# A hybrid layer kernel: another order of time steps, softplus and conv taps in its mixer stage

## The edit

TensorE now issues `spread(q)` between the input and the gate projection of its step, except in the steps that begin a batch (s a multiple of 8), which are as before. ScalarE gets a new order in a step: first tap, decay, softplus and the layer norm's part, weight split, the tanh of gate and of silu, then the high part of the product, the high part of the time steps, and last the high part of the output weights. In steps that begin a batch, decay and softplus stand ahead of the first tap. VectorE does the three later taps ahead of drive and scan. No operation is added or dropped.

```diff
 TensorE
-                    def project_both(p, h=None):
+                    def project_both(p, q=None, h=None):
...
                         project(p, 0, bank[IN], ph["in_mm"])
+                        if q is not None:
+                            spread(q)
                         if h is not None:
                             time_steps(h)
...
-                        if q is not None:
-                            spread(q)
                         if p is not None:
-                            project_both(p, h)
-                        elif h is not None:
-                            time_steps(h)
+                            project_both(p, q, h)
+                        else:
+                            if q is not None:
+                                spread(q)
+                            if h is not None:
+                                time_steps(h)
 ScalarE
-                        if q is not None:
+                        if p is not None and p and p % MT == 0 and q is not None:
                             decay(q)
+                            softplus(h)
                         if p is not None:
                             first_tap(p)
+                        if p is None or p % MT or p == 0:
+                            if q is not None:
+                                decay(q)
+                            if h is not None:
+                                softplus(h)
+                        if h is not None and h % 2 == 0:
+                            layernorm_scalar(act, ph, h // 2)
                         if p is not None and p + 2 < MT:
                             split_high(p + 2)
-                        if q is not None:
-                            product_high(q)
-                            if q + 1 < NT:
-                                out_high(q + 1)
-                        if h is not None:
-                            softplus(h)
-                            if h % 2 == 0:
-                                layernorm_scalar(act, ph, h // 2)
-                            time_high(h)
                         if p is not None:
                             (tanh of gate, tanh of silu)
+                        if q is not None:
+                            product_high(q)
+                        if h is not None:
+                            time_high(h)
+                        if q is not None and q + 1 < NT:
+                            out_high(q + 1)
 VectorE
                             tokens_low(p // MT)
+                        if p is not None:
+                            later_taps(p)
                         if q is not None:
                             drive(q)
                             scan(q)
                         (finish, token_stats)
-                        if p is not None:
-                            later_taps(p)
                         if half_of(s) is not None:
                             time_step(half_of(s))
```

## What the kernel has to compute

```python
proj = h @ in_proj_w.T                      # h: layer-normalised x
gate = sigmoid(h @ gate_proj_w.T)
conv = conv_b
for k in range(4):
    conv = conv + xp[:, k:k + L, :] * conv_w[:, k]     # xp: proj padded by 3 in front
X = silu(conv).reshape(B, L, 16, 64)
dt = softplus(einsum('blhp,hp->blh', X, dt_w) + dt_b)
decay = exp(dt[..., None] * A);  drive = dt[..., None] * Bp * X
states = scan over time of  s = decay * s + drive
combined = (Cp * states + Dp * X).reshape(B, L, 1024) * gate
x = x + combined @ out_proj_w.T
```

## The kernel as it stood

| | before |
|---|---|
| median of 3 runs | 1864.77 us (1857.64 to 1865.78) |
| the profiled execution, its time / span | 1864.57 us / 1862.8 us |
| granted TensorE clock, mean of the span | 0.935 |
| busy share: PE, DVE, ACT, POOL | 84%, 61%, 44%, 16% |
| of 40 us from 1380 us on (mixer), PE, DVE, ACT, POOL busy | 32.7, 26.6, 20.5, 8.8 us |
| granted clock in these 40 us | 0.91 |

### One profiled run, no edit

How to read it: one execution, slowest core, us unless ns; L and a number is a source line. 1 busy time by engine, 2 the same in 40 slices (tenths; PEclk the granted TensorE clock), 3 DMA queues, 4 the chain that set the end, 5 groups by cost and what they waited for, 6 DMA issues and landing times. The chain is left out here.

```text
span 1862.8 us, 19421 instructions
## 1 busy us (share of the span) xinstructions
PE 1573.1 (84%) x6432; PEld 1007.1 (54%) x6432; DVE 1139.6 (61%) x2140; ACT 819.7 (44%) x1692; POOL 300.8 (16%) x219
## 2 busy tenths in 40 slices
PE   0147889989988989889799999888888885999998
PEld 0123333333333333333488888666666664788886
DVE  6946766766666677675245544566666665454443
ACT  3615666665666666666212121354444443212111
POOL 3621112110211121110001101332222222010110
PEclk9988879988899999989899999999999988999999
DMA  7674454445444544450420000100000000500000
GB/s 243 234 178 56 52 74 52 52 52 74 52 52 52 75 52 52 52 74 1 189 89 1 1 0 1 46 23 1 0 1 0 1 1 3 206 23 1 23 23 23
DMA packets 60947, 101.64 MB, mean 55 GB/s; under 512 B 5140, under 2 KB 26396, under 8 KB 60848
## 3 DMA queue, kind: packets, MB, share of 16 engines
q1 hardware_dynamic: 60848, 100.40, 26.4%
HBM read 48.59 MB, written 13.63 MB: 33 GB/s over the span
## 5 line engine op out<-in xcount | busy, mean ns | idle before, releaser
L1088 PE MATMUL bank<-ffn_nH,ffn_wf 128*128 128x512 f32 x768 | 301.9, 393 | 12.2 <-DMA ffn_wf<-ffn_q 12.2
L1088 PE MATMUL bank<-ffn_nL,ffn_wf 128*128 128x512 f32 x768 | 301.3, 392 | 0.0
L1147 ACT ACTIVATE ffn_h<-bank,col 128x512 f32<-128x512 f32 x96 | 66.3, 690 | 409.5 <-PE bank L1088 409.5
L1178 DVE SCALAR_TENSOR_TENSOR ffn_h<-bank,col,ffn_h 128x512 f32<-128x512 f32 x96 | 72.1, 751 | 273.2 <-PE bank L1088 273.2
L584 PE MATMUL bank<-att_Ds,att_Qs 96*128 96x512 f32 x256 | 169.5, 662 | 65.1 <-ACT bank L769 41.8
L944 DVE SCALAR_TENSOR_TENSOR att_E<-bank,att_nmax,att_E 128x512 f32<-128x512 f32 x256 | 190.2, 743 | 40.9 <-ACT att_E L764 40.5
L797 ACT ACTIVATE att_PT<-bank,coef 128x512 f32<-128x512 f32 x256 | 174.6, 684 | 52.3 <-PE bank L601 51.8
L764 ACT ACTIVATE att_E<-bank,att_nmax 128x512 f32<-128x512 f32 x256 | 174.8, 683 | 40.8 <-DVE att_nmax L871 40.8
L871 DVE TENSOR_REDUCE att_nmax<-bank 128x1 f32<-128x512 f32 x256 | 174.1, 680 | 29.7 <-PE bank L574 29.2
L1088 PEld LDWEIGHTS bank<-ffn_nH,ffn_wf 128*128 128x128 f32 x768 | 145.9, 190 | 43.4 <-DMA ffn_wf<-ffn_q 12.9
L1088 PEld LDWEIGHTS bank<-ffn_nL,ffn_wf 128*128 128x128 f32 x768 | 145.9, 190 | 30.5
(11 more groups left out here) (169 smaller groups left out, 2835.2 us busy)
## 6 DMA issues: line engine op xcount, KB each, us to landing
ffn_wf<-ffn_q SPq DMA_DIRECT2D x24, 768.0 KB, 12.2
att_Ks<-att_tmp SPq DMA_DIRECT2D x48, 256.0 KB, 10.2
att_Qs<-att_tmp SPq DMA_DIRECT2D x48, 256.0 KB, 5.8
att_Ds<-att_tmp SPq DMA_DIRECT2D x48, 256.0 KB, 14.6
ffn_q<-setup_q SPq DMA_DIRECT2D x12, 768.0 KB, 4.5
X<-x SPq DMA_DIRECT2D x8, 1024.0 KB, 15.9
out<-X SPq DMA_DIRECT2D x16, 256.0 KB, 2.0
setup_stage<-w_gate SPq DMA_DIRECT2D x12, 256.0 KB, 3.0
```

The lines of the kernel that those rows point to most:

```text
L1088: mm = pe.matmul(bank[2 * j + i % 2][:, :], w[:, k, :], part[:, k, :], start=(k == 0 and part is ph["nH"]), stop=(k == KT - 1 and part is ...
```

## Timing with the edit

New time over old: 0.9894, so faster.

| | before | changed |
|---|---|---|
| median of 9 runs each | 1861.58 us (1857.64 to 1869.55) | 1842.79 us (1836.31 to 1854.64) |
| changed / before | | 0.9894, 95% interval 0.9872 to 0.9916 |
| the profiled execution: time / span | 1864.57 / 1862.8 us | 1850.31 / 1848.5 us |
| granted TensorE clock, mean of the span | 0.935 | 0.934 |
| mixer, first input projection to last output projection matmul | 387.4 us | 365.7 us |

What follows compares the result with a forecast made beforehand. TensorE was taken to set the mixer's pace, its largest stall being the spread's wait for the time steps' low part. Terms -22 - 2 - 3 - 3 + 9 = -21 us, -23 with fewer slow-clock matmuls: 1842 us, range 1832 to 1853.

Steps and rivals of the forecast that it cites:

- the main cause: Mixer, ScalarE: softplus stands behind output weights' high part, which waits for the output projection; change starts softplus about 5 us earlier.
- The spread behind 12 matmuls: TensorE, mixer: spread moves behind 12 matmuls, those to the output's end taking about 2.8 us.
- the earlier low part: Mixer: with softplus starting earlier, the time steps' low part comes some 3 us earlier.
- Four halves gain 5.5 us each: TensorE's spread stall for the time steps' low part falls from 7 us to about 1.5, four times: 22 us.
- Halves that end where a batch begins: Steps that begin a batch: taps push the time step back some 2 us; three halves gain under 1 us each: 2 us.
- The last half: Mixer's last half: gains about 3 us.
- The late finish: Three batch-finishing steps: finish, behind taps, begins about 3.3 us later; TensorE waits some 4 us; 9 us lost.
- Small waits: TensorE, mixer: smaller waits for taps and gate give 3 us back.
- Fewer matmuls at the slow clock: TensorE: slightly fewer slow-clock matmuls move the sum from -21 to -23 us.
- The way to slower: VectorE starts drive and scan about 4 us later; TensorE waits 1 to 2 us in most steps: 1880 us; slower 0.04.

## Looking back

### Why the prediction was right, and where its steps were off

The forecast was 1842 us in a range of 1832 to 1853 us; 1842.79 us was measured. The direction and the main cause held. That the two times agree so closely is luck in part. The forecast took 23 us off 1864.77 us, the median of three runs of the kernel before; the median of nine is 1861.58 us, and the change took 18.8 us off that. In the profile the mixer became 21.7 us shorter. The sum came near that because errors in its terms were small or had opposite signs.

Below, a "half" is four tiles whose time steps are computed together. They are split in a high part (ScalarE) and a low part (VectorE), and the "spread" is TensorE's spreading of both to the channels, so it waits for the low part.

- **Main cause: the softplus no longer waits for the output projection.** ScalarE runs its queue in order. Before, the high part of the output weights stood ahead of the softplus and waited for the step's output projection, and TensorE stood still for 7.23 us at the spread of each half that ends in mid-batch, except the first of all. In all it waited 46.8 us for the time steps before and 22.5 us in the changed kernel. Both directions were tried. Moving only that instruction to the end of the step in the kernel before made it 1826.68 us (ratio 0.9805), more than the whole change gave, with 2.20 us left of each 7.23; putting it back ahead of the softplus in four steps of the changed kernel made it 1872.11 us, and the wait 44.8 us.
- **The spread behind 12 matmuls: 2.8 us expected, 3.2 measured; the earlier low part: 3 us expected, 2.3 measured.** These are the two shares of a half that ends in mid-batch, read from its trace. The high part of the time steps came the expected 3.0 us earlier behind the first tap (9.5 us instead of 12.5), but the low part that follows it on VectorE took 0.65 us longer. With the spread's move alone the kernel took 1887.03 us, so this share pays only beside the rest of the change. What it is worth there stays open: no run kept the spread in its old place with the other two parts changed.
- **"Four halves gain 5.5 us each": three did.** The prediction counted the halves that end in mid-batch as four, 22 us. TensorE's waits at the spread, half by half, were 4.47, 4.78, 7.23, 4.78, 7.23, 4.78, 7.23, 6.31 us before and 4.18, 3.26, 1.72, 3.26, 1.72, 3.25, 1.72, 3.39 us after. Three halves gained 5.51 us each, 16.5 us. The very first (step 4) gained 0.3 us: no tile is being scanned there, so no output weights stood ahead of its softplus, as the loop's condition says. There the 12 matmuls cover 2.7 us (with the spread's move alone the wait was 1.76 us), but the time steps' high part, now behind the tanh of gate and silu and the table load ahead of them, came 2.4 us later after the first tap (9.4 instead of 7.0 us). This step of the prediction was wrong, by 5 us.
- **Halves that end where a batch begins: 2 us expected, 4.6 measured** (about 1.5 us each). The high part of the time steps did come 2.0 us later after the first tap, as expected (8.05 instead of 6.06 us in the last of the three), but TensorE came to the spread 3.5 us later, where 2.8 were reckoned. The last half gained 2.9 us, where 3 were expected. All together the wait fell by 24.3 us, where 27 were expected.
- **The late finish: 9 us expected, 9.8 measured.** TensorE's wait for the batch's last additions went from 2.7 to 12.5 us, up to 4.2 us each, because in these steps the addition stands behind taps that wait for the input projection. With the order of before in these three steps the changed kernel took 1830.56 us, its mixer was 8.0 us shorter, and this wait was 6.4 us.
- **Small waits: 3 us expected, 3.4 measured,** nearly all of it the wait for taps and silu. The waits for the gate, expected to gain, did not: at a batch's start 2.3 us of waits for it became 2.2 us for the tokens' low part.
- **Fewer matmuls at the slow clock: 2 us expected back, 3.4 measured** (the durations of the mixer's matmuls added up to 516.5 and 513.1 us).
- **The way to slower did not come true, and why is worth knowing.** The fear was that VectorE, starting drive and scan some 4 us later in every step, would run past the step. TensorE's part alone took 1887.03 us and ScalarE's part alone 1903.59 us, and the change without the taps' move 1865.63 us, each with 28.9 to 32.0 us of waits for the taps. With the taps first, these waits are 3.5 us in the changed kernel: VectorE still starts drive late, but what the next input projection needs is done first.

So the three parts are one package: the spread behind the input projection and the decay behind the first tap create the problem that the taps' move solves. And the package was more than was needed. The one move on ScalarE, in the kernel before, gets further without the late finish (mixer 356.1 us), and the package with its batch-ending steps repaired only comes level with it (357.7 us).

### What to carry to other kernels

When an engine waits long for a result, follow that result's producer queue back to the first instruction there that waits for something unrelated, and move that one out of the way before moving the consumer. Count in how many iterations the blocking instruction is really there, the first and last ones by themselves. After reordering a pipeline, ask of every engine which of its results is wanted soonest, and put that one first; and look at the rare steps (the end of a batch) by themselves, as an order that is right for the plain step can be wrong there.

### What the runs showed of the hardware that was not expected

**A stall costs more than its length, but not always.** In the changed kernel the granted clock after two stalls of TensorE, and after a shorter one (view of windows: stretch in us, its length, PE busy and count, granted clock, DMA share, GB/s):

```profile
1369.40:1373.00 3.60, 3.48 (x8) 0.50 0.00 0
1373.00:1377.00 4.00, 4.00 (x13) 0.66 0.00 2
1377.00:1384.00 7.00, 7.00 (x32) 1.00 0.00 0
1410.00:1415.00 5.00, 4.92 (x21) 1.00 0.00 0
...
1426.00:1430.00 4.00, 3.63 (x10) 0.61 0.02 4
...
1459.00:1465.00 6.00, 6.00 (x27) 1.00 0.00 0
```

Behind a stall of 3.26 us (until 1369.5 us) the clock was at the lower of its two levels (1.2 GHz, 0.50) and matmuls started 0.43 us apart, until about 1375.6 us; behind one of 4.17 us (until 1426.4) it dipped as well. Behind one of 1.72 us (until 1410.1) it stayed at the full 2.4 GHz, and so it did behind another of 3.25 us (until 1459.0). So like stalls had unlike sequels, and the dips were best taken from totals: with ScalarE's new order alone the kernel had 24.1 us more of waits, and its matmuls' durations added up to 19.8 us more.

**VectorE and GpSimd slowed each other.** With product, time steps and output weights packed together at the end of ScalarE's step, some operations of GpSimd and VectorE took much longer. The group of the product's low part on GpSimd, mean ns after the busy time, in the changed kernel; the mean was 1291 ns before, and the longest single one 1305 ns before and 1922 ns after:

```profile
L1625 POOL TENSOR_TENSOR mix_cbL<-mix_st,mix_cbH 128x512 fp32r<-128x512 f32 x32 | 48.7, 1521 | 211.7 <-ACT mix_cbH L1459 211.7
```

VectorE's low part of the time steps, on the path to the spread, ran into it (GpSimd's timeline first, then VectorE's, changed kernel):

```profile
1408.21 1.27 POOL L1625 TENSOR_TENSOR mix_cbL<-mix_st,mix_cbH 128x512 fp32r<-128x512 f32 x1 [7.93 <-ACT mix_cbH L1459]
```

```profile
1408.68 1.34 DVE L1561 TENSOR_TENSOR mix_dtL<-mix_el,mix_dtH 128x512 fp32r<-128x512 f32 x1 [2.91 <-ACT mix_dtH L1436]
```

It took 1.34 us instead of the 0.69 us of the kernel before. By this difference an estimated 0.65 us of the 1.72 us stall that is left in this half are due to it. The Trainium skill, "SBUF — State Buffer", section "SBUF: two separate sides", says that a VectorE operation with two inputs in SBUF and a GpSimd operation that reads SBUF take one shared pair of ports in turn, each for the whole instruction. The trace fits this: this VectorE operation, which reads two tiles in SBUF, started 0.47 us into GpSimd's and ended 0.54 us behind its end, not far from the 0.69 us that it takes alone.

The table loads of ScalarE (1.28 us each in every row above) were as long as "ScalarE: Activation LUTs" of the Trainium skill has them in "What ACT_TABLE_LOAD costs", about 1283 ns. The same section adds a drain of about 1380 ns to every switch, and this trace shows none: in the changed kernel's step above, the decay ended at 1399.92 us, the load ran from 1399.93 to 1401.21 us, and the next activation began at 1401.23 us.
